# Mixture-of-experts router: each group's pick, counts and places moved up by one round in three engines' orders

### What does this kernel compute?

```python
x = x + gnn(layernorm(x), W, a, adj)          # graph attention, N = 8192 tokens, D = 256
xn = layernorm(layernorm(x)) * gamma + beta    # the feed-forward part: E = 8 experts, K = 2
logits = einsum('bsd,de->bse', xn, Wr) + br
top_vals, top_idx = top_k(logits, 2)
w = softmax(top_vals)
y = sum over the two experts e of w_e * (gelu(xn @ W1[e] + b1[e]) @ W2[e] + b2[e])
return x + y
```

### What was edited?

In round `c`, VectorE used to do `choose` of a group when `c` was 4, 6, 8, ..., and `locate` one round later; TensorE's `positions` and ScalarE's `gates` stood at rounds 5, 7, 9, .... Now `choose` is at 3, 5, 7, ..., `locate`, `positions` and `gates` at 4, 6, 8, .... ScalarE's `read` of a round moves from the end of its iteration to the front. The last group but one is chosen inside the loop; its `locate` and all of the last group stay behind it. No instruction is added or taken away.

```diff
 (ScalarE)
             for i in range(NC + 2):
-                if i >= 2 * GROUP + 1 and i % GROUP == 1:
-                    gates((i - 2 * GROUP - 1) // GROUP)
+                if i >= 3:
+                    read(i - 3)
+                if i >= 2 * GROUP and i % GROUP == 0:
+                    gates((i - 2 * GROUP) // GROUP)
                 if i % GROUP == 0:
                     for c in range(i, min(i + GROUP, NC)):
                         root(c)
                 if i >= 2:
                     turned(i - 2)
                     scored(i - 2)
-                if i >= 3:
-                    read(i - 3)
             read(NC - 1)
             gates(NG - 1)
 (VectorE; above these lines the loop does measure(c), measure(c + 1) in even rounds and normalise(c - 1))
                 if c >= 2 * GROUP and c % GROUP == 0:
-                    choose((c - 2 * GROUP) // GROUP)
-                if c >= 2 * GROUP and c % GROUP == 1:
                     locate((c - 2 * GROUP) // GROUP)
+                if c > GROUP and c % GROUP == 1:
+                    choose((c - GROUP) // GROUP)
             normalise(NC - 1)
-            for g in range(NG - 2, NG):
-                choose(g)
-                locate(g)
+            locate(NG - 2)
+            choose(NG - 1)
+            locate(NG - 1)
 (TensorE; below these lines: by_token(i - 2), turn(i), scores(i - 1))
             for i in range(NC):
-                if i >= 2 * GROUP + 1 and i % GROUP == 1:
-                    positions((i - 2 * GROUP - 1) // GROUP)
+                if i >= 2 * GROUP and i % GROUP == 0:
+                    positions((i - 2 * GROUP) // GROUP)
```

### What does the profiler show before the change?

One profiled execution on the slowest core, in us unless ns is written; L12 is line 12 of the kernel. 1 busy time (PEld: TensorE's weight loads), 2 busy tenths in 40 slices (PEclk: granted clock), 3 DMA queues, 4 the chain that ended last, 5 costly groups with the idle time before them and its releaser, 6 DMA issues. The chain is left out here.

```text
span 2925.0 us, 101890 instructions
## 1 busy us (share of the span) xinstructions
PE 2621.2 (90%) x44926; PEld 2468.6 (84%) x44926; DVE 2522.6 (86%) x3331; ACT 2421.5 (83%) x3931; POOL 558.9 (19%) x458
## 2 busy tenths in 40 slices
PE   7869999999999999999999999999965418999997
PEld 3669999999999999999999999999962207888886
DVE  6989999999999999999999999999974427888886
ACT  6499999999999999999999999999953305566554
POOL 0000000000000000000000000000004663656665
PEclk9989999999999999999999999999986659999999
DMA  6868667665765767666576765663223347887863
GB/s 148 110 104 159 89 95 88 85 81 79 93 78 82 82 80 94 73 83 82 83 83 77 95 78 79 81 82 49 42 52 116 109 146 181 181 180 176 184 164 86
DMA packets 416238, 300.52 MB, mean 103 GB/s; under 512 B 306572, under 2 KB 376596, under 8 KB 407252
## 3 DMA queue, kind: packets, MB, share of 16 engines
q0 software_dynamic: 43200, 109.37, 31.7%
q1 hardware_dynamic: 372596, 184.63, 30.1%
HBM read 385.24 MB, written 129.49 MB: 176 GB/s over the span
## 5 line engine op out<-in xcount | busy, mean ns | idle before, releaser
L687 ACT ACTIVATE g_step<-src,dsharp 128x512 fp8e4<-128x512 f32 x3072 | 1894.9, 716 | 13.9 <-PE g_acc L844 12.6
L844 PE MATMUL g_acc<-V,g_B 128*128 128x130 f16 (+1 forms) x20480 | 1010.5, 210 | 65.4 <-DVE g_B L751 37.3
L844 PEld LDWEIGHTS g_acc<-V,g_B 128*128 128x128 fp8e4 x20480 | 975.0, 98 | 75.6 <-issue 75.0
L844 PE MATMUL g_acc<-V,g_step 128*128 128x130 f16 (+1 forms) x20480 | 1002.6, 209 | 20.9 <-issue 20.7
L844 PEld LDWEIGHTS g_acc<-V,g_step 128*128 128x128 fp8e4 x20480 | 968.4, 97 | 23.9 <-issue 23.6
L751 DVE TENSOR_TENSOR g_B<-g_step,g_A 128x2048 uint32<-128x2048 uint32 x256 | 585.3, 2286 | 15.3 <-ACT g_A L698 6.7
L757 DVE TENSOR_TENSOR g_step<-g_B,g_A 128x2048 uint32<-128x2048 uint32 x256 | 585.2, 2286 | 1.1
L730 DVE TENSOR_SCALAR g_step<-src,ndst 128x512 fp8e4<-128x512 f32 x1024 | 427.8, 481 | 33.0 <-PE g_acc L844 31.2
L59 POOL DMA_DIRECT2D adj_scratch<-in_adj x128 | 116.6, 912 | 1739.4 <-DVE g_B L751 1670.0
L1391 POOL DMA_INDIRECT out<-e_y,e_rows x156 | 293.4, 1881 | 215.3 <-ACT e_y L1429 155.4
L741 DVE TENSOR_SCALAR g_A<-raw 128x2048 fp8e4<-128x2048 fp8e5 x224 | 273.4, 1220 | 0.0
(11 more groups left out here) (178 smaller groups left out, 1878.9 us busy)
## 6 DMA issues: line engine op xcount, KB each, us to landing
adj_scratch<-in_adj POOLq DMA_DIRECT2D x128, 512.0 KB, 8.8
e_rows<-slot_scratch SPq DMA_DIRECT2D x39, 520.0 KB, 4.1
e_w1raw<-in_L_ffn_W SPq DMA_DIRECT2D x39, 512.0 KB, 5.0
e_w2raw<-in_L_ffn_W SPq DMA_DIRECT2D x39, 512.0 KB, 4.5
src<-src_scratch SPq DMA_DIRECT2D x16, 1024.0 KB, 11.0
p_xin<-in_x SPq DMA_DIRECT2D x16, 512.0 KB, 3.4
out<-g_sums POOLq DMA_DIRECT2D x16, 512.0 KB, 11.7
r_xs<-out SPq DMA_DIRECT2D x16, 512.0 KB, 4.2
```

The source lines that it names most:

```text
L687: last = nc.scalar.activation(step[Q % SETS][:, h, jj, :], src[c % 2][:, h, :], ACT.Sigmoid, bias=dsharp[:, QT * q + jj, h:h + 1], scale=S ...
L844: last = nc.tensor.matmul(acc[:, bank, at:at + hi - lo], mask[:, h, jj, t * P:(t + 1) * P], rows[:, lo:hi], start=(q == 0 and jj == 0 and ...
```

### How fast was the old version?

| | before |
|---|---|
| median of three runs | 2927.77 us |
| the profiled execution | 2926.7 us, span 2925.0 us |
| router: first statistics on VectorE | 2184.99 us |
| first `choose` begins | 2210.37 us |
| `choose` of the seventh group (group 6) begins | 2347.53 us |
| first scatter begins | 2223.00 us |
| last scatter begins, first expert matrix product | 2406.02 us, 2422.79 us |

### Faster or slower?

Change in run time: +0.43%.

The changed kernel takes 2939.23 us (median of 6, 2936.66 to 2943.42) against 2926.89 us (median of 6, 2924.43 to 2931.74) for the kernel before: ratio 1.0043, interval [1.003, 1.0056], which is 9 to 16 us slower. The profiled execution took 2939.35 us, its span is 2937.6 us.

The account below looks back on a forecast made before the run. The router was taken as bound by a serial loop through four engines, GpSimd's scatters following. The seventh pick 7.9 us late and a tail 8.4 longer gave +16 us: 2943.5 us, range 2937.5 to 2948.5.

Parts of the forecast that it names:

- The change doesn't shorten the serial loop: Router loop through four engines: all terms of the 23.78 us period stay, only their order changes.
- The first places hardly move: Router start: first pick about 2.7 us earlier, its places 14.2 us behind it, first scatter moved about 1 us at most.
- The period grows by 0.9 us: Router loop: the pick needs the logits just scored, so `by_token` comes on the path; period grows 0.9 to 24.7 us.
- Six periods of 24.7 us put the seventh pick 7.9 us late: Router loop: six periods of 24.7 us put the seventh `choose` near 2355.4, 7.9 us later than 2347.53.
- The tail costs 8.4 us more: Router end: seventh group's counts wait on TensorE behind both last rounds, about 18.9 us instead of 10.5, 8.4 more.
- The strongest way to the other side: Router: counts don't wait for next scores, slots come 11.9 us earlier, period unchanged, about 2916 us; chance of faster 0.03.

### Why was the prediction right?

**The main cause.** The change makes VectorE pick a group (two rounds) ahead of the measurements of the next two rounds. There VectorE stands idle for the logits (6.97 us in each period), and then TensorE stands idle (8.88 us, 4.27 before) through the pick, both measurements and a normalisation. With the pick alone put back behind the measurements, and counts, places, gates and the read left moved, the kernel took 2917.86 us instead of 2939.23, ratio 0.9968 [0.9956, 0.9981] to the kernel before. With read and pick moved and the rest put back it took 2938.86 us, nearly the time of the whole change. With the measurements put ahead of the early pick, into the wait for logits, it took 2918.01 us. So the place of the pick against the measurements decides whether the kernel loses. The loss of 12.3 us is the net of two opposite parts: ScalarE's read moved to the front by itself took 2909.63 us, 18 less than before, and moving the pick as well took it to 2938.86. Where counts, places and gates stand makes no difference with the early pick (2939.23 against 2938.86), but about 8 us with the pick behind the measurements (2917.86 against 2909.63, and every run of the one is slower than every run of the other, if only just: 2914.05 and more against 2913.65 and less). Why isn't shown; in the two traces 3.1 us of it are a stop of GpSimd that no run explains.

**"The change doesn't shorten the serial loop": right.** A period is the time from one group's pick to the next group's. The prediction summed one as pick, normalise, turn, scores, counts, places, two measurements, and normalise, turn, scores again, 23.78 us, and said that all terms stay. The same period in the trace after is 23.90 us with every term in it.

**"The first places hardly move": right.** The first pick comes at 2207.16 us (2207.7 forecast, 2210.37 before), the first scatter at 2222.91 (2223.00 before). Picking 3.2 us earlier is spent on the two measurements, 3.65 us, that now follow. All rounds are behind from here on: the scores of the third round begin at 2217.44 us instead of 2207.66. The period is no shorter, so nothing wins this back, and the scores of the last round begin 11.3 us late (2363.77 against 2352.47).

**"The period grows by 0.9 us": the mechanism right, the size too large.** The turning back of the scores (`by_token`) did come into the loop: from the start of the bias step to the end of the wait for its logits it is now 1.41 us (2302.22 to 2303.63), against 0.78 before (2302.62 to 2303.40). The forecast of 0.9 was 0.6 in the trace. Each of the two normalisations, up to the turning behind it, also takes 0.18 us longer (1.83 against 1.65 us, and 1.80 against 1.62), for a reason that isn't known. But the scores between the first turning and the counts take 2.64 us and not 3.46, since the granted clock rises from 0.5 to 1.00 in their middle. The prediction kept them at their length before. The Trainium skill (TensorE: Matmul & The Clock Gate, What's actually happening) says that the throttled state is the default and that activity releases it; the trace agrees, with 0.50 at the start of both bursts of work in this period and 1.00 at their ends. The net is 0.1 us in this period, not 0.9.

**"Six periods of 24.7 us put the seventh pick 7.9 us late": 3.9 measured, and the periods weren't alike.** The first pick came 3.2 us earlier, so periods that grow by 0.1 us would have left the seventh pick early. It came late (2351.43 against 2347.53) because the six periods together grew by 7.1 us, from 137.16 to 144.27. Half of it, 3.55 us, is the last period: before the change it was only 20.35 us, since no measurements were left to stand in it, and the early pick put the last two there (23.90 us). The other five grew by 3.56 us, most of it in the first two (23.01 to 24.33 and 22.91 to 24.19); what makes these two differ wasn't followed. The prediction had neither. By six equal periods of 24.7 us (2355.9 by its own numbers, where it wrote 2355.4) against the 137.2 us of the trace before, it counted 11.0 us of growth. Its own reason, the turning back of the scores, gives 5.5 of them; the other 5.5 come from taking all six periods before the change as 23.78 us long, which they weren't. That this took in the measurements of the last period was luck.

**"The tail costs 8.4 us more": right in kind, 6.8 measured.** The prediction said that the seventh group's counts stand on TensorE behind both last rounds, which can no longer be done ahead of the pick. From the pick of the seventh of the eight groups to its places it is 17.29 us (18.9 forecast, 10.48 before). With these counts placed ahead of the last round's work it was 9.47 us, and the kernel took 2936.62 us, ratio 1.0031 [1.0021, 1.0042] to the kernel before, where the whole change has 1.0043 [1.003, 1.0056]. The wait is shown; its exact worth isn't, because the intervals overlap.

**The sum.** Forecast +16 us, measured +12.3 (2926.89 to 2939.23), inside the range of 2937.5 to 2948.5. In the trace the seventh pick is 3.9 us late (7.9 forecast) and the tail 6.8 longer (8.4 forecast), together 10.7. The first expert matrix product begins 10.7 us later (2433.53 against 2422.79). The rest of the difference between the spans, 1.9 us, arises behind it and no run explains it; executions of the changed kernel differ by more than that (2936.66 to 2943.42). The prediction also had GpSimd run the last two groups of scatters without a gap. It stops once in the last group, 7.01 us before and 7.18 after, so the sum didn't suffer.

**The strongest way to the other side** was that counts don't wait for the next round's scores, so that all slots come half a period earlier. The changed trace excludes it: the counts begin at 2316.70 us, as soon as the scores that started at 2314.13 let them. What did make the kernel faster wasn't in the prediction: with ScalarE's read alone moved, and the pick where it was, it took 2909.63 us, 18 us less than before, because the pick then waits for nothing and overlaps a turning. The change hid this gain by moving the pick as well.

### What carries over to other kernels?

In a loop that runs through several in-order engines, moving a step earlier in an engine's order can cost more than it gains if the step must wait there, because it puts what it overtakes behind the wait. Before a step is moved up, ask which engine waits for the work that it overtakes: here two measurements and a normalisation, 5.5 us, on which TensorE depended. Move the producer of the awaited data first (here the copy of the logits, 18 us by itself), look at where the wait went, and only then the consumer.

### What did the runs show of the hardware?

- The granted clock was worth as much as the term that the change added: the scores of a round (two products, four records in the trace) took 3.46 to 3.58 us where the clock stayed at 1.2 GHz to their end or nearly, and 2.64 us where it rose in their middle, and in the kernel with the read alone moved the eight transposes of a round took 1.97 us after an idle time of 6.17 us, and those of the next round 1.09 us, 6.6 us later.
- A switch of ScalarE's function table took 1.28 us and nothing more: in the kernel with read and pick moved, the activation before the load ends at 2318.32 us, the load starts at 2318.34 and the next activation at 2319.63. The Trainium skill (ScalarE: Activation LUTs, What ACT_TABLE_LOAD costs) gives 1283 ns for the load, with which the trace agrees, and about 2.66 us with a drain, which it doesn't show here.
- GpSimd stops once, with no wait that the profile can name, and in all seven traces ahead of the same transfer, the 114th of 128, which is the second of the last group. The stop was 7.01 us before, 7.18 after, 7.21 with the pick put back, 4.14 with the read alone moved and 8.54 with the seventh group's counts put ahead. What it is stays open.
